# A four-layer kernel with its convolution zero-padded, its sine product unswapped, and its mixing and routing loops interleaved

## The diff under test

Convolution: the input tile gets three leading blocks of zeros, and each of the four products covers all 128 columns. Mixing: a pair's steps are interleaved with the gate and up products of the next pair, and the last product of a pair's second tile moves behind the next pair's transposes. Routing: the front half of the next pair (ranks, delta, transposes, adapter) is interleaved with the back half of this one; the maximum over the partitions is made by a transpose, a reduction and a small product with ones instead of a GpSimd operation. Projections: the cast to the high part of the weights moves from DVE to ACT; the sine product is one DVE operation over 512 columns instead of two over 256, and POOL swaps the halves in two additions.

```diff
-    xr = sb("xr", [P, KC, NS, NB])
+    xr = sb("xr", [P, 2 * KC - 1, NS, NB])
...
-            sp.dma_start(xr[:], dram["x_rev"]).then_inc(u_in, 16)
+            sp.dma_start(xr[:, KC - 1:], dram["x_rev"]).then_inc(u_in, 16)
...
+            dve.memset(xr[:, 0:KC - 1], 0.0).then_inc(lead_made, 1)
...
                 for d in range(KC):
-                    last = pe.matmul(yps[:, s % BANKS, d * NB:KC * NB].rearrange("p (c b) -> p c b", b=NB),
+                    last = pe.matmul(yps[:, s % BANKS, 0:KC * NB].rearrange("p (c b) -> p c b", b=NB),
                                      toep[:, s, d * P:(d + 1) * P],
-                                     xr[:, 0:KC - d, bass.ds(i * RING + s, 1), :].rearrange("p c o b -> p c (o b)"),
-                                     start=(d == 0), stop=(d == KC - 1))
+                                     xr[:, KC - 1 - d:2 * KC - 1 - d, bass.ds(i * RING + s, 1), :]
+                                     .rearrange("p c o b -> p c (o b)"), start=(d == 0), stop=(d == KC - 1))
...
+            def body(it, first, last):
+                for s in S2:
+                    pe.wait_ge(zm_ready, it * 2 + s + 1)
...
+                    pe.transpose(pt[0:E0 * R0, s, 0:P], zm[:, s, :], k.c("ident")).then_inc(zmT_done, 1)
+                if not first:
+                    hidden(it - 1, 1, False)
+                for s in S2:
+                    pe.wait_ge(zmT_kept, it * 2 + s + 1)
+                    pe.matmul(pb[:, s, :], zmT[:, s, :], lb0[:], start=False, stop=True).then_inc(base0_done, 1)
+                for s in S2:
+                    mixed(it, s, first)
+                    if not last:
+                        gate_and_up(it + 1, s, 1 if first else 2)
+                ranks(it, 0, first, last)
+                hidden(it, 0, first)
+                ranks(it, 1, first, last)
...
-            pool.wait_ge(amx_ready, 1)
-            pool.partition_all_reduce(gmx[:], amx[:], P, bass.bass_isa.ReduceOp.max).then_inc(gmx_ready, 1)
...
+            pe.wait_ge(amx_ready, 1)
+            pe.transpose(ph[0:2, 0, 0:P], amx[:], k.c("ident")).then_inc(amxT_done, 1)
+            pe.wait_ge(peaks_ready, 1)
+            pe.matmul(ph[:, 1, 0:2], ones[:], peaks[:], start=True, stop=True).then_inc(gmx_done, 1)
...
+            def body(it, first, last):
+                base(it, 0, first)
+                if not last:
+                    ranks(it + 1, 0, first)
+                    ranks(it + 1, 1, first)
+                base(it, 1, first)
+                if not last:
+                    delta(it + 1, 0)
+                    delta(it + 1, 1)
+                    turn_x2(it + 1, 0)
+                turn_hw(it, 0)
+                if not last:
+                    turn_x2(it + 1, 1)
+                lora(it, 0)
+                turn_hw(it, 1)
+                if not last:
+                    adapt(it + 1, 0)
+                lora(it, 1)
+                if not last:
+                    widen(it + 1, 0)
+                    adapt(it + 1, 1)
+                turn_x3(it, 0)
+                if not last:
+                    widen(it + 1, 1)
+                turn_x3(it, 1)
...
+            def cast(g, c):
+
+                act.wait_ge(wraw_in[c], g * 16 + 16)
+                if c == 0 and (not isinstance(g, int) or g >= 2):
+                    act.wait_ge(proj_done, (g - 1) * TILES)
+                act.copy(wh[:, bass.ds(g % 2, 1), c, :].rearrange("p o n -> p (o n)"), wraw[:, c, :]).then_inc(whigh, 1)
...
-                dve.tensor_copy(high, wraw[:, c, :]).then_inc(whigh, 1)
                 dve.wait_ge(whigh, g * KC + c + 1)
                 dve.tensor_tensor(low, wraw[:, c, :], high.bitcast(F32), ALU.subtract).then_inc(wlow, 1)
...
-                    for o in range(2):
-                        last = dve.tensor_tensor(dst2[:, :, o], src2[:, :, 1 - o],
-                                                 bc(sinw[:, t, o * HD // 2:(o + 1) * HD // 2], 1, HH), ALU.mult)
-                    last.then_inc(parts_ready, 1)
+                    dve.tensor_tensor(qs[:, t % 2, :].rearrange("p (g d) -> p g d", d=HD), src, bc(sinw[:, t], 1, HH), ALU.mult)\
+                        .then_inc(parts_ready, 1)
...
-                    pool.tensor_tensor(qc[:, t % 4, :], qc[:, t % 4, :], qs[:, t % 2, :], ALU.add).then_inc(sum_ready, 1)
...
+                    for o in range(2):
+                        last = pool.tensor_tensor(cos_part[:, :, o], cos_part[:, :, o], sin_part[:, :, 1 - o], ALU.add)
+                    last.then_inc(sum_ready, 1)
```

More of the change, by code:

```diff
@@ L474, in peeled, with ends_peeled @@
         body(i, False)
+def ends_peeled(eng, n, body):
+    body(0, True, False)
+    with eng.Fori(1, n - 1) as i:
+        body(i, False, False)
+    return body(n - 1, False, True)
 def mix_phase(k):
@@ L556, in body, with gate_and_up @@
                     pool.tensor_tensor(x1b[:, s], x1[:, s], b1[:], ALU.add).then_inc(x1b_ready, 1)
-            peeled(pool, TILES // 2, body)
+            ends_peeled(pool, TILES // 2, body)
         @block.tensor
         def _(pe):
[L561 to L574, removed]
+            def gate_and_up(it, s, round):
+                at = it * 2 + s + 1
+                pe.wait_ge(ys_ready, at)
+                if round >= 1:
+                    pe.wait_ge(x1_ready, at - 2)
+                if round >= 2:
+                    pe.wait_ge(hx_kept, at - 4)
+                for c in range(KC):
+                    for n, (y, w) in enumerate(((ysh, gzh), (ysh, gzl), (ysl, gzh))):
+                        pe.matmul(ps[:, s, 0:NGZ], y[:, s, c, :], w[:, c, :], start=(c == 0 and n == 0),
+                                  stop=(c == KC - 1 and n == 2))
+                for c in range(KC):
+                    for n, (y, w) in enumerate(((ysh, wuph), (ysh, wupl), (ysl, wuph))):
+                        last = pe.matmul(pb[:, s, :], y[:, s, c, :], w[:, c, :], start=(c == 0 and n == 0), stop=False)
+                last.then_inc(proj0_done, 1)
@@ new lines, in mixed @@
+            def mixed(it, s, first):
+                if first:
+                    pe.wait_ge(bd_ready, 1)
+                pe.wait_ge(x1_ready, it * 2 + s + 1)
+                mixer = bd[:].rearrange("p t b d -> p (t b d)")[:, bass.ds((it * 2 + s) * P, P)]
+                for c in range(KC):
+                    last = pe.matmul(pt[:, s, c * P:(c + 1) * P], x1[:, s, c * P:(c + 1) * P], mixer,
+                                     start=True, stop=True)
+                last.then_inc(y1T_done, 1)
@@ new lines, in ranks @@
+            def ranks(it, s, first, last):
+                at = it * 2 + s + 1
+                if first:
+                    pe.wait_ge(w1_in, 80)
+                if not last:
+                    pe.wait_ge(zm_ready, at + 2)
+                pe.wait_ge(y1d_kept, at)
+                for c in range(KC):
+                    pe.matmul(ps[:, s, 192:192 + NH1], y1d[:, s, c, :], a1h[:, c, :], start=(c == 0), stop=(c == KC - 1))
+                pe.wait_ge(y1T_kept, at)
+                for c in range(KC):
+                    pe.matmul(ps[:, s, 256:256 + R1], y1T[:, s, c, :], a1w[:, c, :], start=(c == 0), stop=(c == KC - 1))
@@ new lines, in hidden @@
+            def hidden(it, s, first):
+                if first:
+                    pe.wait_ge(w1l_ready, KC)
+                pe.wait_ge(y1l_kept, it * 2 + s + 1)
+                for c in range(KC):
+                    for n, (y, w) in enumerate(((y1h, w1h), (y1h, w1l), (y1l, w1h))):
+                        last = pe.matmul(ph[:, s, :], y[:, s, c, :], w[:, c, :], start=(c == 0 and n == 0),
+                                         stop=(c == KC - 1 and n == 2))
+                last.then_inc(h_done, 1)
@@ L580, in body @@
                     pe.matmul(pb[:, s, :], zmT[:, s, :], lb0[:], start=False, stop=True).then_inc(base0_done, 1)
-                if first:
-                    pe.wait_ge(bd_ready, 1)
                 for s in S2:
[L584 to L608, removed]
+                    mixed(it, s, first)
[5 more added lines that the diff above has]
+            for s in S2:
+                gate_and_up(0, s, 0)
+            ends_peeled(pe, TILES // 2, body)
+            hidden(TILES // 2 - 1, 1, False)
         @block.scalar
@@ L653, in body @@
+            for s in S2:
+                gates(link, 0, s)
+            pre, PER = link.n, 12
+            def body(it, first, last):
+                link = Link(dve, mix_steps, pre + it * PER - (0 if first else 1))
                 if first:
@@ L661, in body @@
                                       ALU.add).then_inc(x1_ready, 1)
+                if not first:
+                    keep(link, it - 1, 1)
                 for s in S2:
[L663 to L669, removed]
+                    copies(it, s)
+                    if not last:
+                        gates(link, it + 1, s)
                 if first:
                     dve.wait_ge(w1_in, 80)
[L672 to L681, removed]
```

(159 more changed lines are left out.)

269 lines of the change are left out of this document (115 added, 154 removed).

## The computation

```python
# layer 0, convolution: a causal convolution of 512 positions for each of 32 channels
K = _get_kernel(log_dt, C, log_A_real, A_imag, Lq)         # [32, 512]
y = irfft(rfft(u, n=2 * Lq) * rfft(K, n=2 * Lq)[None], n=2 * Lq)[..., :Lq] + u * D[:, None]
# layer 0 feed-forward: x @ W_up.T plus the rank-8 path of one expert of 4
# layer 1, mixing: each sequence's own 32x32 matrix, then x @ W.T and a rank-32 path of gated experts
# layer 2, routing: a rank-16 adapter picked per sequence, then W_base plus the rank-16 paths of 2 experts of 8
# layer 3, projections: q, k, v; q and k normalised and rotated
def _rope(t, pos):
    cos, sin = ...
    t1, t2 = (t[..., :D // 2], t[..., D // 2:])
    return jnp.concatenate([t1 * cos - t2 * sin, t2 * cos + t1 * sin], axis=-1)
```

## Where the time went without the edit

| | |
|---|---|
| median of 3 runs | 1710.8 us (1707.79 to 1713.67) |
| the profiled execution | 1710.68 us, span 1708.9 us |
| PE busy | 1527.7 us, 89% |
| DVE busy | 1022.8 us, 60% |
| POOL busy | 715.2 us, 42% |
| ACT busy | 648.3 us, 38% |
| attention, PE, pT with vb, 128x128 f32, 2560 instructions | 327.4 us busy (128 ns each), 0.0 idle before |
| projection, PE, pq from x3h and wh, 128x512, 384 instructions | 158.6 us busy |
| projection, POOL, sum qc + qs, 128x512, 80 instructions | 132.6 us busy |

### One profiled run, no edit

The page is one execution under the profiler, slowest core; times in us unless marked ns, Lnnn a source line. Parts: engine busy times, 40 slices in busy tenths (PEclk is TensorE's granted clock), DMA queues, the critical chain, the costliest instruction groups (busy, mean ns, idle before and its releaser), DMA issues. The chain is left out here.

```text
span 1708.9 us, 31803 instructions
## 1 busy us (share of the span) xinstructions
PE 1527.7 (89%) x8884; PEld 1308.4 (77%) x8884; DVE 1022.8 (60%) x2596; ACT 648.3 (38%) x1774; POOL 715.2 (42%) x757
## 2 busy tenths in 40 slices
PE   0799959899986999999989899969999999899898
PEld 0787746677766899899878677748998999788787
DVE  8423335448965777677644469846776777534453
ACT  1001012235553555555521145535555555412211
POOL 7704120005455666666600034555666666300200
PEclk9997968899998999999999999979999999999899
DMA  2540020051006767677611321036777777521111
GB/s 104 177 157 0 0 73 26 31 178 38 25 0 181 208 203 208 199 208 207 198 53 49 130 75 46 5 91 184 204 206 201 205 206 206 155 75 40 70 41 37
DMA packets 177443, 200.83 MB, mean 118 GB/s; under 512 B 25747, under 2 KB 133427, under 8 KB 176116
## 3 DMA queue, kind: packets, MB, share of 16 engines
q1 hardware_dynamic: 150372, 118.30, 22.5%
q0 software_dynamic: 27024, 81.95, 16.6%
HBM read 189.59 MB, written 10.57 MB: 117 GB/s over the span
## 5 line engine op out<-in xcount | busy, mean ns | idle before, releaser
L1329 PE MATMUL ops<-pT,vb 128*128 128x128 f32 x2560 | 327.4, 275 | 0.0
L1329 PEld LDWEIGHTS ops<-pT,vb 128*128 128x128 f32 x2560 | 305.8, 192 | 3.1
L1287 POOL DMA_INDIRECT vb<-in_vrows,vidx x256 | 244.5, 955 | 127.7 <-issue 73.2
L1361 ACT COPY pT<-tps 128x640 f32<-128x640 f32 x256 | 177.3, 693 | 305.7 <-PE tps L1317 303.5
L1410 DVE CUSTOM_DVE_ANT_0 smin<-sps,mask 128x576 f32<-128x576 f32 x256 | 194.0, 758 | 160.6 <-PE sps L1306 150.6
L1193 POOL TENSOR_TENSOR qc<-qc,qs 128x512 f32<-128x512 f32 x80 | 132.6, 1657 | 327.7 <-DVE qs L1175 327.7
L1282 POOL DMA_INDIRECT kqb<-in_kpages,kidx x192 | 184.7, 962 | 99.2 <-POOL kidx L1275 50.2
L1372 ACT ACTIVATE pm<-smin,low 128x544 f32<-128x544 f32 x256 | 192.3, 751 | 32.5 <-DVE low L1410 32.0
L1304 PE MATMUL sps<-kqb 128*128 128x288 f32 x512 | 172.7, 419 | 31.1 <-DMA kqb<-in_kpages 25.6
L1061 PE MATMUL pq<-wh,x3h 128*128 128x512 f32 x384 | 158.6, 413 | 14.3 <-DVE wl L1144 14.3
L1316 PE MATMUL tps<-cst,pm 128*128 128x128 f32 x1024 | 153.9, 273 | 0.8 <-DVE pm L1424 0.8
(11 more groups left out here) (318 smaller groups left out, 2644.7 us busy)
## 6 DMA issues: line engine op xcount, KB each, us to landing
kqb<-in_kpages SPq DMA_DIRECT2D x832, 64.0 KB
wraw<-in_wqkv SPq DMA_DIRECT2D x48, 256.0 KB, 3.2
toep<-scratch_kpad SPq DMA_DIRECT2D x16, 512.0 KB, 3.8
worw<-in_wo SPq DMA_DIRECT2D x32, 256.0 KB, 2.6
rtab<-scratch_ropetab SPq DMA_DIRECT2D x2, 2048.0 KB, 11.0
scratch_vnew<-qc SPq DMA_DIRECT2D x16, 256.0 KB, 2.0
vb<-in_vrows,vidx POOLq DMA_INDIRECT x256
vb<-scratch_vnew SPq DMA_DIRECT2D x64, 64.0 KB
```

The costliest lines, as they stand in the source:

```text
L1287: pool.indirect_dma_start(vb[:, s, c, :], None, vrows, bass.IndirectOffsetOnAxis(vidx[:, s, c:c + 1], 0)).then_inc(v_in[s], 16)
L1329: last = pe.matmul(ops[:, us, 0:P], vb[:, s, c, h * HD:(h + 1) * HD], pT[:, us, c * P:(c + 1) * P], start=(c == 0), stop=(c == VC))
L1361: act.copy(pT[:, us, :], tps[:].rearrange("p j n -> p (j n)")[:, 0:(VC + 1) * P]).then_inc(pT_kept, 1)
```

## On the chip

Faster: a run takes 3.7% less time than it did.

The changed kernel took 1645.47 us (median of 4 runs, 1642.97 to 1651.85), the kernel before 1709.32 us (4 runs, 1707.79 to 1713.67). The ratio is 0.963 with a 95% interval of 0.960 to 0.966. The spans of the two profiled executions, 1708.9 and 1650.1 us, differ by 58.8 us and the medians by 63.9 us: the profiled execution of the changed kernel was the slowest of its four (1651.85 us).

The account below looks back on a forecast made before the run. TensorE was taken as busy nearly all the time in the four changed stages, so gains come from its waits and clock. Minus 22, 15, 4.5, 6 and 16 us sum to minus 63, 1648 us; predicted 1650, range 1635 to 1680.

Parts of the forecast that it names:

- forecast minus 22 us: Convolution: the fuller padded stream raises TensorE's clock, about 33 us instead of 56, minus 22 us.
- 4 chances in 10 of nothing: Convolution: padded stream stays at the lower clock, only 41 us go in all, kernel near 1669 us; chance 4 in 10.
- The price of 128 ns per instruction at full clock: Convolution: the attention's 128-column instructions take 128 ns each, set against 214 ns in the convolution.
- forecast minus 15 us: Mixing: the next pair's projections fill the wait for zm, 6.1 us over four pairs, and hold the clock; minus 15 us.
- 4.5 for the maximum: Routing: two small TensorE operations need about 2 us where the cross-partition maximum came after 6.5; minus 4.5 us.
- 6 for the interleaving: Routing: interleaving pairs of 21.2 us with 0.95 us idle at clock 0.90; minus 6 us.
- the exposed first and last halves: Routing: halves left exposed by the interleaving, taken off before arriving at its minus 6 us.
- forecast minus 16 us: Projections: cast on ScalarE and one sine product fewer cut TensorE's wait for qc, 8 us per half, minus 16 us.
- a share to the sine product: Projections: one sine product fewer, together with the cast's move, saves 8 us in each half; no separate size given.
- The strongest case for a slower kernel: Convolution lengthens by 33 us for 60% more columns, interleaved loops stall, clock stays low; about 1725 us, slower chance 0.02.

## Looking back

### Why the prediction was right, and where its steps missed

The forecast was 1650 us, 1635 to 1680; the kernel took 1645.5 us. Its sum was 63 us; the medians differ by 63.9 us and the profiled spans by 58.8 us. The main cause of the measured outcome is TensorE's clock. In convolution, mixing and routing the same work (256, 504 and some 400 instructions) kept TensorE busy for 54.8, 105.8 and 85.0 us before and 33.8, 97.6 and 77.8 us after, 36.4 us less. With 6.2 us less idle time (4.2 us more in the convolution, 2.8 less in mixing, 7.6 less in routing) this makes the 42.6 us that the three stages gave (16.8, 11.0 and 14.8). The projections gave 15.8 us, mainly by shorter waits, as their steady part ran at clock 1.00 before and after. A time at half speed loses half of itself, so (1 minus the clock) times the length is what the clock costs a stretch: 6.1 us of the mixing pair of 29.2 us at 0.79, which came down by 7.5 us to 21.7 us at 1.00, and 2.1 us of the routing pair of 21.2 us at 0.90, which came down by 3.2 us to 18.0 us at 1.00. The total was hit in part by luck: convolution and mixing gave 5.2 and 4.0 us less than forecast and routing 4.3 us more.

Convolution, forecast minus 22 us and 4 chances in 10 of nothing: it went from 56.2 to 39.4 us, minus 16.8. The reading was right that 214 ns per instruction is the 1.2 GHz level although the record says 1.00. With the original narrow products behind 16 wide ones, the same products came every 100 to 105 ns at a granted clock of 1.00 and every 190 to 200 ns at 0.50, so the clock and not the width sets their pace. The record itself wavers: of 12 executions of the kernel before, six have a mean recorded clock of 0.952 to 0.957 and six 0.933 to 0.939, with mean times of 1709 and 1711 us. In the run with the wide products ahead the narrow stream kept a clock it was given and did not raise it again within 12 us of unbroken work; the padded stream raised it about 4 us after its start. With the padding alone the kernel took 1691.8 instead of 1710.2 us. The price of 128 ns per instruction at full clock was too high, 105 ns were measured, but the cold start stood against it. The missing 5 us were a term that the sum left out. The rotary table's store of 2 MB, issued at 75.98 us, took the transfers that a warm TensorE now needs; TensorE waited 4.2 us for Toeplitz rows and then ran cold again for about 5 us. With that store held back the products took 31.0 us from first to last start instead of 37.7. The kernel was no faster for it (1644.4 us), since the store then ended the stage.

Mixing, forecast minus 15 us: minus 11.0. The forecast was that the next pair's products fill the wait and hold the clock. With only this part changed the stage took 104.4 us instead of 116.8, and in the changed kernel the second and third pair run at clock 1.00 in 21.7 and 21.4 us where pairs took 26 to 29. That the clock holds is shown; whether the filled waits or the new order of wide and narrow products holds it is not. What was mis-sized is how soon the clock comes up: the stage still starts cold behind a barrier and its loads (0.71 in the first 22 us), the first full pair ran at 0.85 and gained 0.9 us, and the stage's head and tail, which the sum gave no price, took 1.8 and 1.0 us longer.

Routing, forecast minus 10.5 us (4.5 for the maximum, 6 for the interleaving): minus 14.8. The maximum over partitions fell from 6.5 to 1.4 us, 5.1 us. The rest is 9.7 us. A steady pair had 0.95 us of idle time and 2.1 us of clock to give, and the two steady pairs gave 3.2 us each (21.8 to 18.6 and 21.2 to 18.0 us); the rest is about three times that. The forecast took off too much for the exposed first and last halves. No run changed the routing stage alone, but it took 109.2 to 111.0 us in all four profiled kernels with the old code and 95.2 to 95.4 us in all four with the new; how the 14.8 us part between the maximum and the interleaving is read from the traces.

Projections, forecast minus 16 us: minus 15.8 (8.2 and 7.6). The mechanism was right: the matmuls' wait for the rotated heads fell from 9.3 to 3.6 us in the first half, and that of the weight loads in front of them, which begin the transposes, from 14.3 to 4.5 us. The size was hit in part by luck. The forecast let 8 of the 9.3 us go, but the 3.6 us that are left are the drain behind the last tiles, 3.7 us before as well; the weight loads' wait, which it did not price, fell by 9.8 us and can have made up for it. The forecast gave a share to the sine product, and that step missed: with the old sine product and the cast left on ScalarE the kernel took 1644.0 us, the same.

The unchanged stages moved by 2.1 us at the start, the other way, and by 0.4 and 2.2 us behind. The start is not the change's: the first convolution product came anywhere from 55.6 to 60.5 us in builds whose code up to there was the same but for small parts (60.5 us in the changed kernel, 55.6 us with the table's store held back, 55.9 us with the old sine product).

The Trainium skill ("TensorE: Matmul & The Clock Gate", Part 1) says that the throttled state is the default and that activity releases it. The rows at 0.50 at the start of the padded convolution and after its wait agree. The narrow stream does not: busy for 12 us without a gap it stayed at 0.50, and the measurement decides. This case also bears out its caveat that the clock's trace events have been unreliable: the convolution before is recorded at 1.00 at 214 ns per instruction.

The strongest case for a slower kernel, that padded products would take longer by their columns, did not occur: at 1.00 the padded products took 105 ns and the narrow ones behind the warm-up 105 ns.

### What to carry to other kernels

Check the granted clock against the spacing of like instructions; a TensorE that is busy all the time can still run at half speed. Where a narrow stream runs cold, wider products that cost nothing, or a few wide products ahead of it, can be worth more than removing work (18.4 and 19.8 us here), but the faster stream needs its transfers sooner, so look for what else is sent in that stretch. Interleave the next tile's products into a stage's waits even where the waits are short: here 6.1 us of them came with pairs at 0.79 to 0.89 of the clock, and the interleaved stage was 11.0 us shorter.

### What the runs showed of the hardware that was not expected

The recorded clock of the kernel before is 1.00 in every window of its convolution, at 77 instructions in 16 us (208 ns each). Elsewhere such products came every 190 to 219 ns at 0.50 and every 100 to 105 ns at 1.00.

```profile
74.00:90.00 16.00, 16.00 (x77) 16.00 (x76) 3.75 (x10) 0.00 (x0) 3.53 (x9) 1.00 0.79 284
```

Going up and staying up differed: behind 16 wide products, narrow ones (128 to 32 columns) kept the clock at 1.00 for some 20 us, and after a wait of 4.9 us for a transfer did not bring it back in 12 us.

A DVE operation that reads only SBUF grew beside GpSimd's addition, and the delay moved to whichever operation stood there. In the kernel before the cast took 0.42 us alone and 1.51 us beside the addition:

```profile
353.87 0.42 DVE L1142 CAST wh<-wraw 128x512 fp32r<-128x512 f32 x1
...
383.32 1.66 POOL L1193 TENSOR_TENSOR qc<-qc,qs 128x512 f32<-128x512 f32 x1 [2.42 <-DVE qs L1175]
...
383.76 1.51 DVE L1142 CAST wh<-wraw 128x512 fp32r<-128x512 f32 x1
```

After, with the cast gone, the subtraction behind it took 1.23 us instead of 0.69 (timeline of the changed kernel):

```profile
383.35 2.26 POOL L1375 TENSOR_TENSOR qc<-qc,qs 128x256 f32<-128x256 f32 x2 [1.53 <-DVE qs L1355]
383.79 1.23 DVE L1327 TENSOR_TENSOR wl<-wraw,wh 128x512 f32 x1
```

The products that read PSUM kept their 0.66 us. The Trainium skill ("SBUF — State Buffer", SBUF: two separate sides) describes a port pair shared by VectorE and GpSimd that the one that starts first holds for its whole instruction; these rows agree: less its time alone (0.42 or 0.69 us), each delayed operation would have started within 0.15 us of the end of the addition or of its first half.
